# The keys' growth in a two-layer recurrent kernel: from POOL to DVE

## What was changed

A growth of the keys is now done by DVE, for each lane just ahead of that lane's growth of the queries. POOL waits until the keys of both lanes have grown and then forms the next totals. At level 0 POOL forms the totals alone.

```diff
--- before.py
+++ after.py
@@ -974,6 +974,18 @@
                 left_tot = left_tot.unsqueeze(1).to_broadcast([P, NH, G // (2 * half), half])
                 tt(right, right, left_tot, ALU.mult).then_inc(done["rF_level"][g], 1)
 
+            def grow_k(i, g, l):
+
+                half = 1 << l
+                full(dve, i, g, f"level{l}")
+                if l:
+                    ready(dve, i, g, "tot_level", l, LEVELS - 1)
+                    ready(dve, i, g, "kF_level", l, LEVELS)
+                t = (decay[g] if l == 0 else tot[l - 1][g])[:].rearrange("p (n two) -> p n two", two=2)
+                left = kF[g][:].rearrange("p (n two k) -> p n two k", two=2, k=half)[:, :, 0, :]
+                tt(left, left, t[:, :, 1:2].to_broadcast([P, G // (2 * half), half]), ALU.mult
+                   ).then_inc(done["kF_level"][g], 1)
+
             def hidden(i, g, e):
 
                 n = e % SLOTS
@@ -1063,6 +1075,7 @@
             def start_grow(i):
                 for g in both:
                     ready(dve, i, g, "rF0", NH, NH)
+                    grow_k(i, g, 0)
                     grow_r(i, g, 0)
 
 
@@ -1078,6 +1091,7 @@
                     scores(i, n)
                     for g in both:
                         if n + 1 < LEVELS:
+                            grow_k(i, g, n + 1)
                             grow_r(i, g, n + 1)
                     for g in both:
                         if last_out and n == SUM_AT[g]:
@@ -1335,20 +1349,9 @@
                     tt(tot[l][g][:], pairs(g, l)[:, :, 0], pairs(g, l)[:, :, 1], ALU.mult
                        ).then_inc(done["tot_level"][g], 1)
 
-            def grow_k(i, l):
-
-                half = 1 << l
-                for g in both:
-                    full(pool, i, g, f"level{l}")
-                    if l:
-                        ready(pool, i, g, "tot_level", l, LEVELS - 1)
-                        ready(pool, i, g, "kF_level", l, LEVELS)
-                    left = kF[g][:].rearrange("p (n two k) -> p n two k", two=2, k=half)[:, :, 0, :]
-                    tt(left, left, pairs(g, l)[:, :, 1:2].to_broadcast([P, G // (2 * half), half]), ALU.mult
-                       ).then_inc(done["kF_level"][g], 1)
-
             def inner_level(i, l):
-                grow_k(i, l)
+                for g in both:
+                    ready(pool, i, g, "kF_level", l + 1, LEVELS)
                 if l < LEVELS - 1:
                     totals(i, l)
 
@@ -1379,7 +1382,6 @@
                 for g in both:
                     drained(pool, i, g, "decay")
                 totals(i, 0)
-                grow_k(i, 0)
 
             def main(i, last_out=True):
                 for n in range(E):
```

More of the change, by code:

```diff
@@ L1336, in totals, with inner_level @@
                        ).then_inc(done["tot_level"][g], 1)
-            def grow_k(i, l):
-                half = 1 << l
+            def inner_level(i, l):
                 for g in both:
-                    full(pool, i, g, f"level{l}")
-                    if l:
-                        ready(pool, i, g, "tot_level", l, LEVELS - 1)
-                        ready(pool, i, g, "kF_level", l, LEVELS)
-                    left = kF[g][:].rearrange("p (n two k) -> p n two k", two=2, k=half)[:, :, 0, :]
-                    tt(left, left, pairs(g, l)[:, :, 1:2].to_broadcast([P, G // (2 * half), half]), ALU.mult
-                       ).then_inc(done["kF_level"][g], 1)
-            def inner_level(i, l):
-                grow_k(i, l)
+                    ready(pool, i, g, "kF_level", l + 1, LEVELS)
                 if l < LEVELS - 1:
```

## The computation

```python
w = sigmoid(xn @ Wx @ Ww + bw)              # 1 - w is the decay
k, v, r = xn @ Wk, xn @ Wv, sigmoid(xn @ Wr)
def step(state, inp):
    kt, vt, wt, rt = inp
    state = (1.0 - wt)[..., None] * state + kt[..., None] * vt[..., None, :]
    out = einsum('bhd,bhde->bhe', rt, state)
    return (state, out)
y = outs @ Wo
```

## Baseline

| what | value |
|---|---|
| median of three runs | 599.22 us |
| profiled execution, its own time | 597.92 us |
| its span in the profile | 596.1 us |
| PE (TensorE) busy | 531.4 us, 89% |
| DVE busy | 507.9 us, 85% |
| ACT busy | 404.4 us, 68% |
| POOL busy | 368.8 us, 62% |
| mean granted clock of TensorE | 0.975 |

### Its profile

One profiled execution on the slowest core, in us unless ns is written; L12 is line 12 of the kernel. 1 busy time (PEld: TensorE's weight loads), 2 busy tenths in 40 slices (PEclk: granted clock), 3 DMA queues, 4 the chain that ended last, 5 costly groups with the idle time before them and its releaser, 6 DMA issues. The chain is left out here.

```text
span 596.1 us, 18167 instructions
## 1 busy us (share of the span) xinstructions
PE 531.4 (89%) x6694; PEld 428.2 (72%) x6694; DVE 507.9 (85%) x1429; ACT 404.4 (68%) x840; POOL 368.8 (62%) x376
## 2 busy tenths in 40 slices
PE   3689989999989998999989999899989999899491
PEld 2468957887678876788578876788667885788471
DVE  5887598988988899988989889989999869887757
ACT  5536786668847878569856788479775688538252
POOL 4855356656866477764876468764777637664414
PEclk9979999999999999999999999999999999999786
DMA  8064012711154020730136110640207211540101
GB/s 258 6 209 114 2 37 68 204 55 37 36 178 146 0 71 18 210 97 19 53 124 157 44 51 22 179 143 1 71 21 218 52 36 35 157 133 2 36 1 36
DMA packets 47492, 49.74 MB, mean 83 GB/s; under 512 B 5952, under 2 KB 30528, under 8 KB 47296
## 3 DMA queue, kind: packets, MB, share of 16 engines
q1 hardware_dynamic: 47424, 48.75, 28.2%
HBM read 44.27 MB, written 4.46 MB: 82 GB/s over the span
## 5 line engine op out<-in xcount | busy, mean ns | idle before, releaser
L714 ACT ACTIVATE act_sq<-u 128x512 f32<-128x512 f32 x128 | 76.1, 624 | 106.0 <-DVE u L984 79.8
L500 PEld LDWEIGHTS bank_y<-late,act_sq 128*128 128x128 f32 x1024 | 124.1, 193 | 13.8 <-ACT act_sq L714 9.4
L500 PE MATMUL bank_y<-late,act_sq 128*128 128x128 f32 x1024 | 126.9, 277 | 3.5 <-ACT act_sq L714 3.5
L1347 POOL TENSOR_TENSOR kF<-kF,tot 128x256 f32<-128x256 f32 x96 | 90.1, 959 | 63.4 <-PE bank_c L468 34.5
L975 DVE TENSOR_TENSOR rF<-rF,tot 128x512 f32<-128x512 f32 x96 | 88.3, 961 | 14.8 <-PE bank_c L477 8.6
L984 DVE SCALAR_TENSOR_TENSOR u<-bank_h,cw_b 128x512 f32<-128x512 f32 x128 | 82.7, 681 | 11.4 <-ACT act_sq L714 5.0
L491 PE MATMUL bank_h<-xnT_hi,w_hi 128*128 128x512 f32 x128 | 58.7, 459 | 8.3 <-DVE att L1166 4.5
L1317 POOL TENSOR_TENSOR rs<-ve,minus_half 128x4 f32<-128x4 f32 x32 | 35.3, 1104 | 27.3 <-DVE ve L943 27.2
L492 PE MATMUL bank_h<-xnT_hi,w_lo 128*128 128x512 f32 x128 | 51.3, 400 | 0.0
L493 PE MATMUL bank_h<-xnT_lo,w_hi 128*128 128x512 f32 x128 | 51.2, 400 | 0.0
L1421 POOL TENSOR_TENSOR o_out<-att,gate 128x512 f32<-128x512 f32 x14 | 17.8, 1274 | 52.4 <-DVE att L1186 52.4
(11 more groups left out here) (173 smaller groups left out, 1346.3 us busy)
## 6 DMA issues: line engine op xcount, KB each, us to landing
cw_b<-cw_rows SPq DMA_DIRECT2D x128, 256.0 KB, 4.5
x_in<-x SPq DMA_DIRECT2D x16, 256.0 KB, 5.1
x_res<-x SPq DMA_DIRECT2D x16, 256.0 KB, 3.2
out<-o_out SPq DMA_DIRECT2D x16, 256.0 KB, 2.3
late<-in_late SPq DMA_DIRECT2D x1, 1024.0 KB, 8.3
cw_rows<-rootT SPq DMA_DIRECT2D x64, 4.0 KB, 1.4
w_tile<-in_w SPq DMA_DIRECT2D x1, 512.0 KB, 7.0
early<-in_early SPq DMA_DIRECT2D x1, 483.5 KB, 6.2
```

The costliest lines, as they stand in the source:

```text
L500: last = mm(at("moe", g)[:, j * P:(j + 1) * P], act_sq[g][:, j * P:(j + 1) * P], w2[:, e, :], start=(e == 0 and j == 0), stop=(e == E - 1) ...
L714: af(act_sq[g][:], u[g][:], ACT.Square).then_inc(done["act_sq"][g], 1)
L1347: tt(left, left, pairs(g, l)[:, :, 1:2].to_broadcast([P, G // (2 * half), half]), ALU.mult).then_inc(done["kF_level"][g], 1)
```

## Forecast, written ahead of the run

TensorE was taken to bound most of each turn, with DVE having room except after the moments of the sum. Adding 1.6 us there to 599.2 gave 600.8 us, range 596.5 to 608.

## On the chip

New time over old: 1.0084, so slower.

The changed kernel takes 604.55 us, the median of four runs (604.02 to 604.56), beside 599.18 us before (four runs); the ratio is 1.0084, with a 95% interval of 1.0069 to 1.0099. It is slower by 5.4 us. The profiled execution took 604.02 us, its span is 601.4 us; TensorE is busy for 532.9 us, DVE for 517.3 (9.4 more), POOL for 267.2 (101.6 less), and TensorE's granted clock is 0.975 as before.

The account below looks back on a forecast made before the run.

Parts of the forecast that it names:

- The cost of one growth: On DVE, 0.69 us for each query growth once the keys are gone, 0.42 us for a key growth.
- The sum for a level: Two lanes' growths on DVE cost 2.22 us, against 1.73 us for the query pair before: about 0.5 us added.
- That TensorE hides the extra DVE work at levels 2 to 5: DVE's added 0.5 us at each of these levels finds room; DVE had waited 0.72 us for TensorE before.
- That totals come no later: POOL's two key growths, 2.20 us, ended later than DVE's new pair will, so POOL's totals are not delayed.
- The 0.2 us a turn at the moments of the sum: Step from 333.6: `u` comes 0.4 us later, perhaps half absorbed behind ACT's expansion; 8 turns, 1.6 us.
- The slower way that the prediction named: Steps with moments and `u` turn DVE-bound, passing on the levels' extra work: 1.6 us a turn, 13 in all, 612 us.

## Review

### Why the prediction missed the main cost

The main cause is a collision on DVE in the step that grows level 2. Since the change POOL has to wait for DVE's level-1 keys before it forms totals, and its two sums `ysum`, which belong to the turn before and take 2.53 us in all, come behind that wait. They used to be over before the step; now they run into it, and two DVE operations there, the small `bias_x` of the next turn and the first key growth, take 0.79 us instead of 0.15 and 1.04 us instead of 0.42. With `ysum` moved ahead of the wait, and all key growths left on DVE, the kernel took 600.82 us instead of 604.55: 3.7 of the 5.4 us. Each against the kernel before in its own rounds, it is 0.30% slower instead of 0.84%.

- **The cost of one growth** was right: 0.42 us for keys and 0.69 us for queries were expected, medians of 418 and 683 ns were measured. The sum for a level was too high, because DVE starts an operation before the one ahead of it is counted as over (a query growth at 333.34, where the key growth ahead of it ends at 333.42): at level 5 the four growths of the two lanes span 333.00 to 334.97, 1.97 us instead of the 2.22 expected. The pair of query growths there had taken 1.72 us before, so the addition was 0.25 us rather than 0.5. Nor is it the same at each level, as the sum had it from one pair of 1.73 us: the old pair of level 2 took 1.42 us, that of level 6 2.15 us.
- **That TensorE hides the extra DVE work at levels 2 to 5** was right at levels 2 to 4 for the work by itself. In the changed kernel no TensorE time is lost behind the growths of levels 3 and 4, and with only level 2's keys moved the kernel took 600.45 us, a ratio of 1.0010 (0.9998 to 1.0022), though DVE needed 0.55 us more from one `u` to the next. At level 5 it was not hidden, as told below.
- **That totals come no later** is the step that failed. The prediction had totals come no later because POOL's two key growths, 2.20 us, ended later than DVE's would. That compared how long the key growths take on POOL and on DVE, at one level, and not when they can begin at each. At level 4, where it was read, it held: the totals start 2.81 us later (330.59 instead of 327.78), TensorE runs 3.2 us later. At level 1 POOL grew the keys as soon as TensorE was done with the level and POOL with its gate, at 311.01; DVE gets to them only after the attention's end, `u` and scores, at 317.11. So the level-1 totals went from 312.40 to 318.75 and `ysum` from 313.12 to 319.69, while TensorE itself was only 2.7 us later. A POOL operation that nobody waited for in that step thus met the engine that had least room. Its cost was on no line of the sum: DVE lost 1.24 us between two `u`, TensorE 0.53 us in each of six turns, and 0.38 us in the seventh, which has no `bias_x` and where a query growth is held instead, for 1.76 us. The other side of the move, the end of the old overlap of `ysum` with level 1's queries (1.84 us for one of them before, 0.69 now), returned only about 0.1 us a turn.
- **The 0.2 us a turn at the moments of the sum** came out at 0.24 us in the turn that was read, but on another path. Forecast was that `u` comes 0.4 us later in the step that grows level 6, and that ACT, late itself, absorbs half. In that step, in the turn that was read, DVE became faster: 3.51 us from the growth to `u` instead of 3.70, since the old query growths, beside POOL's, had taken 2.15 us. The delay arose one step earlier, at level 5: that `u` came 0.23 us later against TensorE, ACT's expansion followed it, and the next squares, which ACT does behind the expansion, passed all of it on. With level 5's keys alone back on POOL the kernel took 603.08 us, 1.5 us less, where seven turns at 0.24 us would be 1.7; turn 0, which the sum had counted too, loses nothing there. That the 1.6 us of the forecast and these 1.7 us agree is luck in part.
- **The account**: from the end of turn 0's expert loop to that of turn 7's, TensorE's lag (how much later its instructions start than in the kernel before) grows by 4.88 us. The collision gives 6 x 0.53 + 0.38 = 3.6 us, expert 7's first and expert 6's second product 7 x 0.24 = 1.7 us, the return after level 1 some -0.6 us; 0.2 us are not assigned, most of it between turns 0 and 1. With `ysum` moved the lag grows by 1.24 us over the same turns, with `ysum` cut short by 1.41. In the first turn alone the profiles of the five kernels lie 0.5 to 2.0 us behind the kernel before, without an order that follows what was changed; that was not pursued, and it limits how closely single profiles can be compared.

The forecast time was 600.8 us with no change of over 0.5% as the likeliest; the measured change is +0.84%. The 604.55 us lie inside the stated range, 596.5 to 608, but by its width: 1.6 us of loss were forecast, on a path that was not the one, and the 3.6 us of the collision were in no term. The slower way that the prediction named, DVE-bound steps passing on all of the extra work, did not happen either.

That the two operations were held up, and not just slow, is seen in their ends: `bias_x` ends at 321.00, the first `ysum` (1.29 us from 319.69) at 320.98; the key growth ends at 322.50, 0.28 us after the second `ysum` at 322.22. Both ends lie behind the sum's by less than the operation's own 0.15 and 0.42 us, so not the whole of it came after the sum. `u`, which reads one input from PSUM, took its usual 1.29 us for two, to 320.30, though the first `ysum` ran beside the second of them. The Trainium skill, page "SBUF — State Buffer", section "SBUF: two separate sides", says that DVE and GpSimd (POOL) share one pair of SBUF ports under an exclusive lock held for a whole instruction, and that a DVE operation with two SBUF inputs needs it against a GpSimd operation that reads SBUF. The traces agree: both held operations have two SBUF inputs, and they are short as soon as `ysum` is moved (0.16 and 0.47 us) or short itself (0.16 and 0.47 us). The runs show that the overlap with `ysum` makes them long; that the ports are the reason is argued from this agreement, and no run separates them from another cause.

### What to carry to other kernels

When work moves from one engine to another, follow the order of the engine that loses it as well: a wait that replaces the work can begin far later, and everything behind it in that engine's program moves along. Then look at what the late operations meet; here a pair of sums that cost TensorE some 0.1 us a turn in one place cost it some 0.5 us a turn in another, and changing POOL's order in one place made the kernel 3.7 us faster. A step's spare time is spent by the sum of its burdens: the serial work alone fitted, the serial work with the collision did not.

### What the runs showed of the hardware

- Of two query growths (DVE) beside key growths (POOL) not each was slowed alike: of the two of level 3, 4 or 5 before, the first took about 0.69 us and the second 1.11 to 1.16 us. At level 0 the median had been 1.33 us; after the change none there is above 0.69 us.
- A tiny operation was held as long as a large one: `bias_x`, 128x8 elements, has a median of 778 ns in the changed kernel and 164 ns before; the key growth, 128x256, took 1.04 us instead of 0.42. In the turn shown both start some 0.77 us ahead of the end of a sum.
